# One VectorE instruction for both batches of a masked-score product, in a Mamba-2 layer on one Trainium2 core

## The chip, the cores and the metric

The kernel is one program on one core of one Trainium2 chip. The metric is the device time of an execution in microseconds (us). A core has TensorE (matmuls; its weight loads are listed apart as PEld), VectorE (DVE), ScalarE (ACT), GpSimd (POOL) and SyncE (SP), which here issues all transfers. Each engine works through its own queue in order, and semaphores tie the queues together.

## The reference, cut to what matters

Four batches of 256 tokens go through a Mamba-2 layer with 128 heads of 64 channels in 8 groups, beside a feed-forward layer, and then through a second, small layer. The change lies in the chunked scan (`_ssd`). Each output of a head is a masked, decayed attention over the positions before it:

```
dA = jnp.swapaxes(dtc, 2, 3) * A[None, None, :, None]
cs = jnp.cumsum(dA, axis=-1)
seg = cs[..., :, None] - cs[..., None, :]
Lmat = jnp.where(tri, jnp.exp(seg), 0.0)
xdt = xc * dtc[..., None]
scores = jnp.einsum('bclhn,bcshn->bchls', Cc, Bc) * Lmat
Ydiag = jnp.einsum('bchls,bcshp->bclhp', scores, xdt)
```

`Cc` and `Bc` are shared by the 16 heads of a group, so the bare scores are one matrix per batch and group; `Lmat`, the decay factors, is another for every head.

## The kernel before

The program first runs the feed-forward layer (to about 292 us), then a loop over 16 pairs, and from about 1735 us the second layer. A pair `d` is one of the 8 groups (`g`) with two of the four batches (`p`). A pair has ten steps `q`; step `q` projects one tile of 128 channels of x, B or C, and `c = q - 2` is the chunk of 128 output channels, that is two heads. Work on a chunk is spread over the following steps.

In step `q`, TensorE runs x_proj (12 matmuls, L1260), then from c=1 on: transposes of chunk c-1 (L1281), `gate` of chunk c (12 matmuls, L1270), out_product of chunk c-3 if there is one (12 matmuls, L1316) and `within` of chunk c-1 (16 matmuls of half the array's columns, eight per batch, L1303). `within` multiplies the masked scores E of chunk c-1 by x. Step 0 of the next pair has the transposes and `within` of chunk 7 and out_product of chunk 5, but no gate; step 3 (c=1) and step 4 (c=2) have gate and no out_product.

E comes about so: ScalarE raises the differences of the cumulative sums to decay factors (`decay`, L643; one half for each batch b), and VectorE multiplies them in place by the bare scores `cbm` (`scores`, L972, called a score product here: 768 elements a partition, two heads by 384). One such product stands for batch 0, one for batch 1. `within` waits for batch 0's product ahead of its first eight matmuls, and for batch 1's ahead of the other eight (`sc_done`).

VectorE's queue in a step of c >= 2 is written out by hand: y_sum and gated (the output of chunk c-2, L981 and L986), score product of c-1 for batch 0, tap 1 (L957; taps 1 to 3 are the causal convolution of this step's x_proj, tap 0 is ScalarE's, L623), low_y (L991), tap 2, score product of c-1 for batch 1, tap 3, gate (L976), silu (L963). The next x_proj waits for tap 3 (`conv_step`), as it overwrites the same bank. In step 3 (c=1) both products of chunk 0 stand side by side behind mean_square (L996), and ahead of the four sums that add the previous pair's output (`add_out`, L1002); these need the RMS factors, which GpSimd raises to the power -1/2 (L356) once mean_square is done. GpSimd otherwise splits weights into high and low parts (L325), masks csb (L352) and adds squares. In the pairs with odd d up to 13 it also splits the next group's weights of x and gate; these are called split pairs here.

Of the kernel before, what the change touches and what calls it, by code (L numbers as in the profile page):

```python
# [11 lines left out]
ALU = mybir.AluOpType  # L12
# [9 lines left out]
CT = GROUP // 128  # L22
# [4 lines left out]
SPAN = SEQ + SEQ // 2  # L27
# [15 lines left out]
def at_least(engine, sem, value):  # L43

    if not isinstance(value, int) or value > 0:
        engine.wait_ge(sem, value)


def program(nc, hid, in_wT, conv_par, norm_par, out_wT, dt_bias, neg_a, d_row, ln_w,
# [3 lines left out]
    with ctx:  # L53
# [15 lines left out]
        def at(name, offset, shape, dt=F32):  # L69
            return nc.alloc_sbuf_tensor_at(name, [128, *shape], dt, offset=arena_at + offset)  # L70
# [8 lines left out]
        E = at("E", LOOP + 12288, [2, 2, 2, SPAN])  # L79
# [6 lines left out]
        cbm = at("cbm", LOOP + 45056, [2, SPAN])  # L86
# [441 lines left out]
        def _(act):  # L528
# [84 lines left out]

            def copy_cb(d, b):
                act.wait_ge(S["cb_done"], 2 * d + b + 1)
                at_least(act, S["sc_done"], 2 * CT * d)
                nc.scalar.activation(cbm[:, b, :], PS[:, (BT, BY)[b], 0:SPAN], ACT.Copy).then_inc(S["cbm_ready"], 1)

            def first_tap(d, t):
# [165 lines left out]
        def _(dve):  # L785
# [90 lines left out]
            def ffn_half(half):  # L876
                dve.wait_ge(S["down_done"], 1 + half * FT + FT)
                tot = total[:, half * 4:half * 4 + 4, :]
                nc.vector.tensor_tensor(tot, tot, PS[:, 0:4, :], ALU.add).then_inc(S["ffn_in"], 1)
# [70 lines left out]
            def tap(d, t, k):  # L950

                if k == 1:
                    dve.wait_ge(S["id_done"], XT * d + t + 1)
                else:
                    dve.wait_ge(S["conv_step"], 3 * (XT * d + t) + k - 1)
                dst = acc[:, t % 2, :, k:]
                nc.vector.scalar_tensor_tensor(out=dst, in0=by_batch(PS[:, BX, :])[:, :, 0:SEQ - k], scalar=tap_par(d, t, 3 - k),  # L957
                                               in1=dst, op0=ALU.mult, op1=ALU.add).then_inc(S["conv_step"], 1)
# [4 lines left out]
                nc.vector.scalar_tensor_tensor(out=dst, in0=thc[:], scalar=1.0, in1=acc[:, t % 2].rearrange("p b t -> p (b t)"),  # L963
                                               op0=ALU.add, op1=ALU.mult).then_inc(S["silu_done"], 1)

            def scores(d, c, b):

                dve.wait_ge(S["exp_done"], 2 * (CT * d + c) + b + 1)
                if c == 0:
                    dve.wait_ge(S["cbm_ready"], 2 * d + b + 1)  # L970
                m = cbm[:, b, :].rearrange("p (a l) -> p a l", a=1).to_broadcast([128, 2, SPAN])
                nc.vector.tensor_tensor(E[:, c % 2, b], E[:, c % 2, b], m, ALU.mult).then_inc(S["sc_done"], 1)  # L972

            def gate(d, c):
                dve.wait_ge(S["gth_done"], CT * d + c + 1)
                nc.vector.scalar_tensor_tensor(out=sg[:, c % 2, :], in0=thg[:], scalar=1.0, in1=PS[:, BG, :], op0=ALU.add, op1=ALU.mult).then_inc(S["sg_ready"], 1)  # L976

            def y_sum(d, c):
                dve.wait_ge(S["y_mm"], CT * d + c + 1)
                w = par_all[:, d // 2, 5 * XT + CT + c:5 * XT + CT + c + 1]  # L980
                nc.vector.scalar_tensor_tensor(out=PS[:, BY, :], in0=xs[:, c % 2, :], scalar=w, in1=PS[:, BY, :], op0=ALU.mult, op1=ALU.add).then_inc(S["y_done"], 1)  # L981

            def gated(d, c):
                dve.wait_ge(S["y_done"], CT * d + c + 1)
                dve.wait_ge(S["sg_ready"], CT * d + c + 1)
                nc.vector.tensor_tensor(PS[:, BY, :], PS[:, BY, :], sg[:, c % 2, :], ALU.mult).then_inc(S["yg_done"], 1)  # L986

            def low_y(d, c):
                dve.wait_ge(S["sq_done"], CT * d + c + 1)
                w = par_all[:, d // 2, 5 * XT + c:5 * XT + c + 1]  # L990
                nc.vector.scalar_tensor_tensor(out=yn_lo[:, c % 2, :], in0=PS[:, BY, :], scalar=w, in1=yn_hi[:, c % 2, :].bitcast(F32),  # L991
                                               op0=ALU.mult, op1=ALU.subtract).then_inc(S["lo_done"], 1)

            def mean_square(d):
                dve.wait_ge(S["rms_mm"], d + 1)
                nc.vector.tensor_scalar(small[:, 18:22], PS[:, BT, RMS:RMS + 4], 1.0 / (4 * GROUP), EPS, ALU.mult, ALU.add).then_inc(S["ms_ready"], 1)  # L996
# [8 lines left out]
            def double(g, p, d):  # L1005

                after_first = not (isinstance(d, int) and d == 0)
                e, o = d - 1, 1 - p
                for q in range(XT):
                    c = q - 2  # L1010
                    if q == 0:
                        if after_first:
                            y_sum(e, CT - 2)
                            gated(e, CT - 2)
                            scores(e, CT - 1, 0)
                        tap(d, q, 1)
                        if after_first:
                            low_y(e, CT - 2)
                        tap(d, q, 2)
                        if after_first:  # L1020
                            scores(e, CT - 1, 1)
                        tap(d, q, 3)
                        if not after_first:
                            ffn_half(1)
                    elif q == 1:
                        if after_first:
                            y_sum(e, CT - 1)
                            gated(e, CT - 1)
                        tap(d, q, 1)
                        tap(d, q, 2)  # L1030
                        if after_first:
                            low_y(e, CT - 1)
                        tap(d, q, 3)
                        gate(d, 0)
                    elif c == 0:
                        for n in (1, 2, 3):
                            tap(d, q, n)
                    elif c == 1:
                        if after_first:
                            mean_square(e)  # L1040
                        scores(d, 0, 0)
                        scores(d, 0, 1)
                        if after_first:
                            add_out(o, e, 0)
                            add_out(o, e, 1)
                        tap(d, q, 1)
                        if after_first:
                            add_out(o, e, 2)
                        tap(d, q, 2)
                        if after_first:  # L1050
                            add_out(o, e, 3)
                        tap(d, q, 3)
                        gate(d, c)
                    else:
                        y_sum(d, c - 2)
                        gated(d, c - 2)
                        scores(d, c - 1, 0)
                        tap(d, q, 1)
                        low_y(d, c - 2)
                        tap(d, q, 2)  # L1060
                        scores(d, c - 1, 1)
                        tap(d, q, 3)
                        gate(d, c)
                    silu(d, q)
# [8 lines left out]
            e = PAIRS - 1  # L1073
            y_sum(e, CT - 2)
            gated(e, CT - 2)
            scores(e, CT - 1, 0)
            scores(e, CT - 1, 1)
            low_y(e, CT - 2)
            dve.wait_ge(S["o_added"], 4 * e)
            tile_statistics(0, TT // 2, S["bn2_done"])  # L1080
# [105 lines left out]
        def _(pe):  # L1186
# [107 lines left out]
            def within(d, c):  # L1294

                pe.wait_ge(S["xT_ready"], CT * d + c + 1)
                at_least(pe, S["lo_done"], CT * d + c)
                for b in range(2):
                    pe.wait_ge(S["sc_done"], 2 * (CT * d + c) + b + 1)
                    for s in range(2):  # L1300
                        for h in range(2):
                            rows = slice(64 * h, 64 * h + 64)
                            a = mm(PS[rows, BY, b * SEQ + s * 128:(b + 1) * SEQ], xT[:, c % 2, 2 * b + s, rows], E[:, c % 2, b, h, ROWS[s]],  # L1303
                                   start=s == 0, stop=s == 1, skip_group_check=True)
                a.then_inc(S["y_mm"], 1)
# [96 lines left out]
            for s in range(2):  # L1402
                for half in range(2):
                    for k in range(KT):
                        a = mm(PS[64 * half:64 * half + 64, 4 + s, 0:SEQ], win[:, k, :],
                               xn2T[:, k, half * HALF + s * SEQ:half * HALF + (s + 1) * SEQ], start=k == 0, stop=k == KT - 1)
# [25 lines left out]
            with pe.Fori(0, DEPTH) as l:  # L1432
# [20 lines left out]
                for n in range(4):  # L1453
# [6 lines left out]
                    for half in range(2):  # L1460
                        q = slice(64 * half, 64 * half + 64)
                        a = mm(PS[:, 2 + 4 * f + half, 0:SEQ], w1[q, f * 128:(f + 1) * 128], hv[q, s, :], start=True, stop=True)
                    a.then_inc(S["up_done"], 1)
                for s in range(2):
                    pe.wait_ge(S["hh_done"], 4 * l + 2 * s + 2)
                    for half in range(2):
                        for f in range(2):
                            a = mm(PS[64 * half:64 * half + 64, s, 0:SEQ], w2[:, f, :], ffh[:, s, f, half * SEQ:(half + 1) * SEQ],
                                   start=f == 0, stop=f == 1)
# [70 lines left out]
```

## Time and profile before

| | us |
|---|---|
| median of 3 executions (1923.14 to 1924.36) | 1923.43 |
| the profiled execution | 1922.79 |
| its span (first to last instruction) | 1921.0 |
| TensorE busy | 1831.7 (95%) |
| VectorE busy | 1360.1 (71%) |
| ScalarE busy | 1163.5 (61%) |
| GpSimd busy | 771.3 (40%) |
| score products, 256 of mean 1165 ns | 297.0 |

Busy time is time with an instruction under way. A profile row gives the start, the duration, the engine, the line, the operation with output and inputs, and in brackets how long the engine had been idle before and what ended that. Records of neighbouring instructions of one engine overlap a little: a tap of 0.74 us is followed by the next after 0.66.

### The profile page before, as it was taken

Reading aid. Unit: us, or ns where it says so; the run is one execution under the profiler, and the core shown is the slowest. Engines: PE = TensorE matmul, PEld = TensorE weight load, DVE = VectorE, ACT = ScalarE, POOL = GpSimd, SP = SyncE. Lnnn points to the kernel's source line nnn. Section 1 sums busy time; section 2 is a strip of 40 time slices with the busy share of each in tenths; the row PEclk is TensorE's granted clock in tenths of the full one; section 3 lists DMA queues with packets and bytes.
Section 4 is the critical chain, followed back from the end, with each engine's and each line's share of the span. In section 5 each row is a group of like instructions: output and inputs, shape, how many; then the busy total and the mean of one; then the engine's idle time right before and its main releaser. Section 6 shows DMA issues by size and latency. Waiting matters only on the chain.

```text
span 1921.0 us, 26936 instructions
## 1 busy us (share of the span) xinstructions
PE 1831.7 (95%) x9444; PEld 1407.7 (73%) x9444; DVE 1360.1 (71%) x1909; ACT 1163.5 (61%) x2394; POOL 771.3 (40%) x694
## 2 busy tenths in 40 slices
PE   7999999999999999999999999999999999995877
PEld 5767877778777777777777777777777777774343
DVE  6565447687778777876877687768777877774655
ACT  3434347676758676766676667667676867662231
POOL 4511233355236433633463356245534643232211
PEclk9999999999999999999999999999999999997888
DMA  4223442444234333423442444234323533222001
GB/s 135 89 82 115 143 142 88 127 128 136 83 121 144 104 105 129 146 88 114 136 149 75 122 138 147 67 127 141 123 83 121 157 97 98 88 77 81 1 0 44
DMA packets 172640, 205.95 MB, mean 107 GB/s; under 512 B 11617, under 2 KB 116449, under 8 KB 172386
## 3 DMA queue, kind: packets, MB, share of 16 engines
q1 hardware_dynamic: 172514, 204.32, 33.7%
q8 instruction: 73, 1.20, 0.3%
q14 instruction: 53, 0.43, 0.1%
HBM read 200.35 MB, written 3.93 MB: 106 GB/s over the span
## 4 chain that ended last, share of the span: by engine, by line
PE 74%; DVE 11%; issue 7%; ACT 4%; POOL 2%; DMA 1%; SPq 1%; POOLq 0%; DVEq 0%; ACTq 0%
PE PS L1260 21%; PE PS L1316 17%; PE PS L1270 14%; PE PS L1303 8%; PE PS L1231 6%; DVE acc L957 4%; PE PS L1242 3%; PE PS L1281 2%; DVE total L1002 2%; ACT acc L623 1%; DVE E L972 1%; POOL small L356 1%; POOL lstat L512 1%; DVE yn_lo L991 1%; PE PS L1291 1%
## 5 line engine op out<-in xcount | busy, mean ns | idle before, releaser
L957 DVE SCALAR_TENSOR_TENSOR acc<-PS,par_all,acc 128x510 f32<-128x510 f32 (+2 forms) x480 | 356.1, 742 | 206.5 <-ACT acc L623 204.6
L643 ACT ACTIVATE E<-csb,bias_t 128x256 f32<-128x256 f32 (+1 forms) x1024 | 381.1, 448 | 91.0 <-PE PS L1303 88.7
L325 POOL TENSOR_TENSOR wo_lo<-wo_raw,wo_hi 128x512 fp32r<-128x512 f32 x128 | 164.3, 1284 | 500.7 <-ACT wo_hi L667 500.7
L972 DVE TENSOR_TENSOR E<-E,cbm 128x768 f32<-128x768 f32 x256 | 297.0, 1165 | 0.0
L1260 PE MATMUL PS<-xn_hi,wx_hi 128*128 128x512 f32 x640 | 266.2, 416 | 5.2 <-DVE acc L957 5.2
L1260 PE MATMUL PS<-xn_lo,wx_hi 128*128 128x512 f32 x640 | 251.2, 393 | 0.0
L1260 PE MATMUL PS<-xn_hi,wx_lo 128*128 128x512 f32 x640 | 250.6, 392 | 0.0
L343 POOL TENSOR_TENSOR sqsum<-sqsum,sq 128x512 f32<-128x512 f32 x112 | 147.5, 1317 | 178.5 <-ACT sq L662 178.5
L1270 PE MATMUL PS<-xn_hi,wg_hi 128*128 128x512 f32 x512 | 210.3, 411 | 0.0
L1303 PE MATMUL PS<-E,xT 128*64 128x256 f32 (+1 forms) x2048 | 199.3, 334 | 8.1 <-DVE E L972 7.2
L1316 PE MATMUL PS<-wo_hi,yn_hi 128*128 128x512 f32 x512 | 203.3, 397 | 3.1 <-POOL wo_lo L325 3.1
L629 ACT ACTIVATE thc<-acc 128x512 f32<-128x512 f32 x160 | 101.1, 632 | 172.0 <-DVE acc L957 172.0
L1270 PE MATMUL PS<-xn_hi,wg_lo 128*128 128x512 f32 x512 | 200.4, 391 | 0.0
L1316 PE MATMUL PS<-wo_hi,yn_lo 128*128 128x512 f32 x512 | 200.0, 391 | 0.0
L1316 PE MATMUL PS<-wo_lo,yn_hi 128*128 128x512 f32 x512 | 199.8, 390 | 0.0
L1270 PE MATMUL PS<-xn_lo,wg_hi 128*128 128x512 f32 x512 | 199.1, 389 | 0.0
L1303 PEld LDWEIGHTS PS<-E,xT 128*64 128x64 f32 x2048 | 126.9, 136 | 95.2 <-issue 45.3
L623 ACT ACTIVATE acc<-PS,par_all 128x512 f32<-128x512 f32 x160 | 124.6, 779 | 109.1 <-PE PS L1260 108.5
L325 POOL TENSOR_TENSOR wx_lo<-wx_raw,wx_hi 128x512 fp32r<-128x512 f32 x80 | 107.5, 1344 | 160.4 <-ACT wx_hi L569 160.4
L981 DVE SCALAR_TENSOR_TENSOR PS<-xs,par_all,PS 128x512 f32<-128x512 f32 x128 | 96.4, 753 | 97.5 <-PE PS L1303 97.5
L352 POOL TENSOR_SCALAR_AFFINE_SELECT csb<-csb 128x1024 f32<-128x1024 f32 x128 | 141.4, 1105 | 41.7 <-DMA csb<-cs_rows 40.4
L1260 PEld LDWEIGHTS PS<-xn_hi,wx_hi 128*128 128x128 f32 x640 | 120.3, 188 | 48.8 <-issue 15.1
(169 smaller groups left out, 3388.3 us busy)
## 6 DMA issues: line engine op xcount, KB each, us to landing
csb<-cs_rows SPq DMA_DIRECT2D x128, 768.0 KB, 5.1
wo_raw<-out_wT_in SPq DMA_DIRECT2D x128, 256.0 KB, 2.7
wx_raw<-in_wT_in SPq DMA_DIRECT2D x80, 256.0 KB, 2.9
wg_raw<-in_wT_in SPq DMA_DIRECT2D x64, 256.0 KB, 2.9
xb_raw<-gate_wT_in SPq DMA_DIRECT2D x28, 256.0 KB, 3.0
xb_raw<-up_wT_in SPq DMA_DIRECT2D x28, 256.0 KB, 3.3
dw_raw<-down_wT_in SPq DMA_DIRECT2D x28, 256.0 KB, 2.6
out<-total SPq DMA_DIRECT2D x8, 256.0 KB, 2.1
```

What stands on the lines that cost most here:

```text
L325: nc.gpsimd.tensor_tensor(lo, value, hi.bitcast(F32), ALU.subtract).then_inc(done, 1)
L343: nc.gpsimd.tensor_tensor(sqsum[:], sqsum[:], sq[:], ALU.add).then_inc(S["sqs_done"], 1)
L352: nc.gpsimd.affine_select(own, own, [[0, 4], [0, 2], [1, 128]], ALU.is_ge, masked, base=0, channel_multiplier=-1).then_inc(S["cs_masked"], 1)
L623: nc.scalar.activation(acc[:, t % 2], by_batch(PS[:, BX, :]), ACT.Identity, bias=tap_par(d, t, 4), scale=tap_par(d, t, 3)).then_inc(S["id_ ...
L643: a = nc.scalar.activation(E[:, c % 2, b, h, ROWS[s]], csb[:, c % 2, h, b, ROWS[s]], ACT.Exp, bias=bias_t[:, 4 * (d % 2) + 2 * b + s, GH * ...
L957: nc.vector.scalar_tensor_tensor(out=dst, in0=by_batch(PS[:, BX, :])[:, :, 0:SEQ - k], scalar=tap_par(d, t, 3 - k), in1=dst, op0=ALU.mult, ...
L972: nc.vector.tensor_tensor(E[:, c % 2, b], E[:, c % 2, b], m, ALU.mult).then_inc(S["sc_done"], 1)
L1231: a = mm(PS[:, 4 + 2 * slot + u, :], xb[:, slot, hw, k, u * 128:(u + 1) * 128], (nx_hi, nx_lo)[hx][:, k, half * HALF:(half + 1) * HALF], s ...
L1260: a = mm(PS[:, BX, :], (wx_hi, wx_lo)[hw][:, t, k, :], (xn_hi, xn_lo)[hx][:, k, p * HALF:(p + 1) * HALF], start=k == 0 and n == 0, stop=k ...
L1270: a = mm(PS[:, BG, :], (wg_hi, wg_lo)[hw][:, c, k, :], (xn_hi, xn_lo)[hx][:, k, p * HALF:(p + 1) * HALF], start=k == 0 and n == 0, stop=k ...
L1303: a = mm(PS[rows, BY, b * SEQ + s * 128:(b + 1) * SEQ], xT[:, c % 2, 2 * b + s, rows], E[:, c % 2, b, h, ROWS[s]], start=s == 0, stop=s == ...
L1316: a = mm(PS[:, BO + j, :], (yn_hi, yn_lo)[hy][:, c % 2, j * 128:(j + 1) * 128], (wo_hi, wo_lo)[hw][:, c % 2, :], start=c == 0 and n == 0, ...
```

## The change

The two score products of a chunk become one instruction over 1536 elements a partition, at the place where the second one stood. It waits for the decay factors of both batches. TensorE waits once for it, ahead of all 16 matmuls. The counts of `sc_done` are halved everywhere.

```diff
-            def scores(d, c, b):
+            def scores(d, c):
-                dve.wait_ge(S["exp_done"], 2 * (CT * d + c) + b + 1)
+                dve.wait_ge(S["exp_done"], 2 * (CT * d + c) + 2)
                 if c == 0:
-                    dve.wait_ge(S["cbm_ready"], 2 * d + b + 1)
-                m = cbm[:, b, :].rearrange("p (a l) -> p a l", a=1).to_broadcast([128, 2, SPAN])
-                nc.vector.tensor_tensor(E[:, c % 2, b], E[:, c % 2, b], m, ALU.mult).then_inc(S["sc_done"], 1)
+                    dve.wait_ge(S["cbm_ready"], 2 * d + 2)
+                m = cbm[:].rearrange("p b (a l) -> p b a l", a=1).to_broadcast([128, 2, 2, SPAN])
+                nc.vector.tensor_tensor(E[:, c % 2], E[:, c % 2], m, ALU.mult).then_inc(S["sc_done"], 1)
...
                         y_sum(d, c - 2)
                         gated(d, c - 2)
-                        scores(d, c - 1, 0)
                         tap(d, q, 1)
                         low_y(d, c - 2)
                         tap(d, q, 2)
-                        scores(d, c - 1, 1)
+                        scores(d, c - 1)
                         tap(d, q, 3)
                         gate(d, c)
...
                 pe.wait_ge(S["xT_ready"], CT * d + c + 1)
                 at_least(pe, S["lo_done"], CT * d + c)
+                pe.wait_ge(S["sc_done"], CT * d + c + 1)
                 for b in range(2):
-                    pe.wait_ge(S["sc_done"], 2 * (CT * d + c) + b + 1)
                     for s in range(2):
```

The same is done in step 0 (`scores(e, CT - 1)` at the place of the second, between tap 2 and tap 3), in step 3 (one call for two, behind mean_square) and after the last pair (one for two, ahead of low_y). ScalarE's `copy_cb` waits for `CT * d` instead of `2 * CT * d`.

VectorE's queue in a step of c >= 2, before; steps 4 to 9 of every pair are like this, and step 0 has the same rows but for gate:

```order
L981 SCALAR_TENSOR_TENSOR PS<-xs,par_all,PS 128x512 [waits y_mm]
L986 TENSOR_TENSOR PS<-PS,sg 128x512 [waits sg_ready,y_done]
L972 TENSOR_TENSOR E<-E,cbm 128x768 [waits exp_done]
L957 SCALAR_TENSOR_TENSOR acc<-PS,par_all,acc 128x2x255 [waits id_done]
L991 SCALAR_TENSOR_TENSOR yn_lo<-PS,par_all,yn_hi 128x512 [waits sq_done]
L957 SCALAR_TENSOR_TENSOR acc<-PS,par_all,acc 128x2x254 [waits conv_step]
L972 TENSOR_TENSOR E<-E,cbm 128x768 [waits exp_done]
L957 SCALAR_TENSOR_TENSOR acc<-PS,par_all,acc 128x2x253 [waits conv_step]
```

and with the change:

```order
L981 SCALAR_TENSOR_TENSOR PS<-xs,par_all,PS 128x512 [waits y_mm]
L986 TENSOR_TENSOR PS<-PS,sg 128x512 [waits sg_ready,y_done]
L957 SCALAR_TENSOR_TENSOR acc<-PS,par_all,acc 128x2x255 [waits id_done]
L991 SCALAR_TENSOR_TENSOR yn_lo<-PS,par_all,yn_hi 128x512 [waits sq_done]
L957 SCALAR_TENSOR_TENSOR acc<-PS,par_all,acc 128x2x254 [waits conv_step]
L972 TENSOR_TENSOR E<-E,cbm 128x1536 [waits exp_done]
L957 SCALAR_TENSOR_TENSOR acc<-PS,par_all,acc 128x2x253 [waits conv_step]
```

Batch 0's product has moved behind low_y and tap 2, into batch 1's.

TensorE's queue at the end of step 4, from gate to the next x_proj, before (`E,xT` is `within`):

```order
L1270 MATMUL PS<-xn_hi,wg_lo 128x512
L1303 MATMUL PS<-E,xT 64x256 [waits sc_done,lo_done,xT_ready]
L1303 MATMUL PS<-E,xT 64x256
L1303 MATMUL PS<-E,xT 64x128 x2
L1303 MATMUL PS<-E,xT 64x256 [waits sc_done]
L1303 MATMUL PS<-E,xT 64x256
L1303 MATMUL PS<-E,xT 64x128 x2
L1260 MATMUL PS<-xn_hi,wx_hi 128x512 [waits wx_split,conv_step]
```

and with the change, whose lines are numbered four lower here:

```order
L1266 MATMUL PS<-xn_hi,wg_lo 128x512
L1299 MATMUL PS<-E,xT 64x256 [waits sc_done,lo_done,xT_ready]
L1299 MATMUL PS<-E,xT 64x256
L1299 MATMUL PS<-E,xT 64x128 x2
L1299 MATMUL PS<-E,xT 64x256 x2
L1299 MATMUL PS<-E,xT 64x128 x2
L1256 MATMUL PS<-xn_hi,wx_hi 128x512 [waits wx_split,conv_step]
```

The wait in the middle is gone, and the one ahead of the first matmul now stands for both batches.

## Rows read from the trace of the kernel before

**Rows 1.** Busy time (count): PE, PEld, DVE, ACT, POOL; clock, DMA, GB/s
```profile
400.00:1000.00 600.00, 596.60 (x3220) 468.19 (x3221) 462.10 (x614) 422.99 (x902) 288.81 (x226) 1.00 0.39 122
```
**Rows 2.** Timeline of a plain step (c=3): start, duration, engine, line, operation, count
```profile
1054.56 0.95 DVE L972 TENSOR_TENSOR E<-E,cbm 128x768 f32<-128x768 f32 x1
...
1057.56 1.52 PE L1303 MATMUL PS<-E,xT 128*64 128x256 f32 x16
...
1059.01 0.50 PE L1260 MATMUL PS<-xn_hi,wx_hi 128*128 128x512 f32 x1
```
**Rows 3.** Timeline of place B, the product of c=1 in step 4
```profile
1036.34 0.87 PE L1303 MATMUL PS<-E,xT 128*64 128x256 f32 x8
1036.56 0.95 DVE L972 TENSOR_TENSOR E<-E,cbm 128x768 f32<-128x768 f32 x1
...
1037.56 0.87 PE L1303 MATMUL PS<-E,xT 128*64 128x256 f32 x8 [0.35 <-DVE E L972]
...
1038.36 0.50 PE L1260 MATMUL PS<-xn_hi,wx_hi 128*128 128x512 f32 x1
```
**Rows 4.** Timeline of place B in a split pair
```profile
1127.77 0.95 DVE L972 TENSOR_TENSOR E<-E,cbm 128x768 f32<-128x768 f32 x1
...
1129.57 0.50 PE L1260 MATMUL PS<-xn_hi,wx_hi 128*128 128x512 f32 x1
```
**Rows 5.** Timeline of place A, the product of c=7 in step 0
```profile
1004.87 0.95 DVE L972 TENSOR_TENSOR E<-E,cbm 128x768 f32<-128x768 f32 x1
1005.16 1.59 PE L1303 MATMUL PS<-E,xT 128*64 128x256 f32 x16
...
1006.68 0.50 PE L1260 MATMUL PS<-xn_hi,wx_hi 128*128 128x512 f32 x1
```
**Rows 6.** Durations: L972 in ns (min/median/max), L1085 as busy us, mean ns
```profile
L972 DVE TENSOR_TENSOR E<-E,cbm x256: 945/950/1942, 295.4 to 1729.3; 128x768 f32<-128x768 f32 x128
...
L1085 DVE TENSOR_TENSOR lin_w<-lin_w,lin_mask 128x2048 f32<-128x2048 f32 x1 | 2.3, 2292 | 8.0 <-DMA bout_row<-bout_in 8.0
```
**Rows 7.** Timeline of place C, products of c=0 in step 3, with the power
```profile
1022.88 1.83 DVE L972 TENSOR_TENSOR E<-E,cbm 128x768 f32<-128x768 f32 x2
1023.05 1.67 POOL L356 TENSOR_TENSOR small<-small 128x4 f32<-128x4 f32 x1 [3.17 <-DVE small L996]
1024.82 1.41 DVE L1002 SCALAR_TENSOR_TENSOR total<-PS,small,total 128x512 f32<-128x512 f32 x2
...
1026.50 0.75 DVE L957 SCALAR_TENSOR_TENSOR acc<-PS,par_all,acc 128x510 f32<-128x510 f32 x1 [0.27 <-ACT acc L623]
...
1029.14 0.73 DVE L957 SCALAR_TENSOR_TENSOR acc<-PS,par_all,acc 128x506 f32<-128x506 f32 x1
...
1030.21 0.50 PE L1260 MATMUL PS<-xn_hi,wx_hi 128*128 128x512 f32 x1
```
**Rows 8.** What ended VectorE's idle time before the taps of L957: us, times
```profile
  ACT acc L623: 204.6, 152
```
**Rows 9.** Timeline of a product that meets a GpSimd pass over SBUF
```profile
1131.89 1.29 POOL L325 TENSOR_TENSOR wx_lo<-wx_raw,wx_hi 128x512 fp32r<-128x512 f32 x1
...
1132.07 1.93 DVE L972 TENSOR_TENSOR E<-E,cbm 128x768 f32<-128x768 f32 x1
```
**Rows 10.** GpSimd's power, ns (min/median/max); the shortest is outside the loop
```profile
L356 POOL TENSOR_TENSOR small<-small x16: 1022/1674/1739, 385.9 to 1747.1; 128x4 f32<-128x4 f32 x16
```
**Rows 11.** Timeline of place C, split pair: taps 1 and 3, x_proj
```profile
1117.57 0.74 DVE L957 SCALAR_TENSOR_TENSOR acc<-PS,par_all,acc 128x510 f32<-128x510 f32 x1
...
1120.20 0.74 DVE L957 SCALAR_TENSOR_TENSOR acc<-PS,par_all,acc 128x506 f32<-128x506 f32 x1
...
1121.08 0.50 PE L1260 MATMUL PS<-xn_hi,wx_hi 128*128 128x512 f32 x1
```
**Rows 12.** TensorE's stop in the first layer; busy time behind it
```profile
79.19 0.55 PE L1242 MATMUL PS<-dw_hi,h_hi 128*128 128x512 f32 x1 [1.83 <-DVE h_lo L867]
...
79.50:82.92 3.42, 3.42 (x9) 2.67 (x8) 3.29 (x5) 1.12 (x2) 0.00 (x0) 0.50 0.00 0
```

More of the change, by code:

```diff
@@ L615, in copy_cb @@
                 act.wait_ge(S["cb_done"], 2 * d + b + 1)
-                at_least(act, S["sc_done"], 2 * CT * d)
+                at_least(act, S["sc_done"], CT * d)
                 nc.scalar.activation(cbm[:, b, :], PS[:, (BT, BY)[b], 0:SPAN], ACT.Copy).then_inc(S["cbm_ready"], 1)
@@ L1014, in double @@
                             gated(e, CT - 2)
-                            scores(e, CT - 1, 0)
                         tap(d, q, 1)
@@ L1020, in double @@
                         if after_first:
-                            scores(e, CT - 1, 1)
+                            scores(e, CT - 1)
                         tap(d, q, 3)
@@ L1040, in double @@
                             mean_square(e)
-                        scores(d, 0, 0)
-                        scores(d, 0, 1)
+                        scores(d, 0)
                         if after_first:
@@ L1075, in _ @@
             gated(e, CT - 2)
-            scores(e, CT - 1, 0)
-            scores(e, CT - 1, 1)
+            scores(e, CT - 1)
             low_y(e, CT - 2)
```

## The prediction

> **What bounds the kernel now.** I read first the busy shares by stretch, then the timeline of single steps, then who waits for whom, each of VectorE, TensorE and GpSimd. Between 400 and 1000 us TensorE is busy 596.60 of 600 us at granted clock 1.00 (its full level, 2.4 GHz), VectorE 462.10 [rows 1]. So in the pair loop the end moves by what TensorE is made to wait, and by nothing else. The change touches only VectorE's queue and one TensorE wait, so each place where a score product stands is looked at for one thing: how long before `within` is it done?
>
> A plain step (c from 2 to 6, 80 of the 128 products) has room. The second product starts at 1054.56, `within` starts at 1057.56, and its 16 matmuls take 1.45 us, to the next x_proj at 1059.01 [rows 2]. The product is done 2.05 us before it is wanted.
>
> Place B, the product of c=1, one in each of the 16 pairs, has none. No out_product stands between gate and `within` there. `within` starts at 1036.34 on the first batch, the second batch's product starts only at 1036.56 and takes 0.95, TensorE sits idle 0.35 us and takes up the second eight matmuls at 1037.56, 0.05 after the product's end; x_proj follows at 1038.36 [rows 3]. In the pairs where the next group's weights are split it is 0.2 us later still: product at 1127.77, x_proj at 1129.57 [rows 4].
>
> Place A, the product of c=7 in step 0 of the next pair, 15 times (the last pair's is treated below), is just in time: no gate product stands there. `within` starts at 1005.16, the second product runs 1004.87 to 1005.82, and the second eight matmuls want it at about 5.9 [rows 5].
>
> **The change, part by part.** *Length of the new instruction.* A product of 768 elements takes 0.950 (median), one of 2048 elements with both inputs in SBUF 2.292 us [rows 6]. That is (2.292 - 0.950) / 1280 = 1.05 ns an element, so 1536 elements take 0.950 + 768 x 1.05 = 1.75 to 1.76; I take 1.75. Two in a row now take 1.83 [rows 7], so the merging itself saves 0.08 us of VectorE and nothing of TensorE.
>
> *Where it starts.* The first product leaves its place between `gated` and tap 1. Does tap 1 then come sooner, and the rest behind it? No: 152 of the 160 first taps follow an idle wait for ScalarE's first tap, 204.6 us in all [rows 8], and that one follows x_proj or the squares, not a product. So the merged product starts where the second one starts now, and what it frees is idle time.
>
> *Places A and B.* B: start 1036.56, end 1038.31, first matmul 0.05 later at 1038.36, 16 matmuls of 1.45 us plus 0.07 for starting from standstill (the second eight took 0.80 from 1037.56 to 1038.36 [rows 3], where a run without a stop gives eight 0.73), next x_proj at 1039.88 instead of 1038.36: 1.52 us. In the other pairs: 1127.77 + 1.75 + 0.05 + 1.52 = 1131.09 instead of 1129.57 [rows 4], again 1.52. A: 1004.87 + 1.75 + 0.05 + 1.52 = 1008.19 instead of 1006.68 [rows 5], 1.51. It is one rule: 0.80 for the longer product, 0.72 for eight matmuls that used to run under it. Tap 3 behind it comes 0.80 later, and ends some 0.8 us before the late x_proj that needs it, so it adds nothing. 31 x 1.52 = 47.1 us.
>
> What is late next? Behind place B all of VectorE and ScalarE is 0.8 late while TensorE is 1.5 late, so they are ahead of it and place c=2 has more room than before. A product that meets a GpSimd pass over SBUF stands still until that is through: 1132.07 to 1134.00 while GpSimd runs from 1131.89 to 1133.18 [rows 9], that is 0.82 after its end instead of 0.95 after the start. In seven pairs c=2 and c=3 meet such a pass. With 0.6 us for it the merged product takes up to 2.35, against 3.00 of lead in the plain step [rows 2]; these two steps have less lead, 1.7 and 2.5 us, but the earlier first product that stretched GpSimd's queue is gone and TensorE is 1.5 later. I take nothing for them, up to 7 x 0.7 = 5 us for the range.
>
> *Place C, c=0, both products already side by side.* They only become one instruction and `within` comes 4 us later. But GpSimd's power for the RMS factors is asked for while they run, and needs the way to SBUF. Alone it takes 1.022, in the loop 1.674 [rows 10]. It starts at 1023.05, the first product ends at 1023.84, the power ends at 1024.72: 0.88 after the first product, as it would if it read its four values between the two products (alone it has about 0.14 of start and 0.88 of work). With one product there is no between: it reads at 1024.63 and ends near 1025.51, 0.80 later. Then the two output sums that start at 1024.82 start at 1025.62, each holds VectorE 0.65, so tap 1 starts at 1026.93 instead of 1026.50, where it now waits 0.27 for ScalarE [rows 7]: 0.43 late. Tap 3 at 1029.57 ends at 1030.31, and x_proj, which needs it, moves from 1030.21 to 1030.36; the rest of the 0.43 reaches place B through tanh, y_sum and the first tap, and B's product sets TensorE there. So 0.43 in each of 8 pairs. In the seven pairs with weight splits tap 1 stands right behind the sums at 1117.57 with no idle time, tap 3 runs from 1120.20 to 1120.94 and x_proj starts at 1121.08 [rows 11]: there all 0.80 goes through by place B. 8 x 0.43 + 7 x 0.80 = 9.0 us. If the power doesn't need the gap this is 0.
>
> The Trainium skill, "SBUF — State Buffer", section Terms, says that the port pair which VectorE and GpSimd share is an exclusive lock, held for the full instruction, and the loser fully blocks. The products agree [rows 9]; the power doesn't, since the second product runs while the power is under way [rows 7]. By the rule to the letter the power would run its whole 1.02 behind the merged product, 0.94 later than now, and place C would cost 8 x 0.57 + 7 x 0.94 = 11.1 instead of 9.0.
>
> *The last pair.* Its two products of c=7 stand side by side, and `within` waits for low_y behind them: 0.08 us gained. TensorE's single wait for both batches is the stall already counted; ScalarE's copy of the masked scores waits for a value that is long reached, 0.
>
> **The sum.** 47.1 + 9.0 - 0.1 = 56.0. On the profiled execution (1922.79, of it 1921.0 span) this gives 1978.8; the median of the runs shown is 0.64 above that execution, so 1979.4. A measurement can tell about 0.2% (3.9 us) from no change.
>
> **Rivals.** 1: *The power doesn't need the gap*, for example because its end and the second product's end (1024.71 against 1024.72) coincide by a common cause. Then 1923.4 + 47.0 = 1970.4. For it: that coincidence. Against: the 0.88. Chance 0.24.
> 2: *The clock.* TensorE will stand still about 1.95 us at 16 places B (2.2 in the split pairs) and 1.5 at A; now the longest stop inside the loop is under 1 us. After a stop of 1.83 us behind sparse transposes the granted clock was 0.50 for 3.42 us, its level of 1.2 GHz [rows 12]; that costs 1.7 us of work. Against: the loop is dense on both sides of a stop. If half the places B fell: 8 x 1.7 = 14, 1993. Chance 0.08.
> 3: *VectorE hands the freed time on.* If the second place came forward by the 0.87 that the first product occupied, each of the 31 places would cost 0.65: 20 + 9 = 29, 1952. Against: the idle time before tap 1 [rows 8]. Chance 0.07, with all that comes back in part.
> 4: *The same, on the other side.* The first product sometimes occupies 1.84 (1.92 less 0.08). From 1.52 forward, places A and B no longer lose. If all 31 moved by 1.84 and place C were free: 31 x (1.52 - 1.84) = -10, 1913. It needs a queue without idle time ahead of tap 1, and every row says otherwise. Chance 0.02, and 0.02 for ending between, within 0.2%.
> 5: *The change isn't what it says*: that VectorE's instruction is split again or runs faster than an element a cycle. The order shows 1536 elements in one instruction; at twice the pace (0.95 long) A and B would cost 0.72 each, 22 us, 1945. Chance 0.02.
>
> **The numbers.** My case, 1979.4, has 0.55. From 1970.4 (rival 1), less 3 for products or restarts shorter than taken, to 1979.4 plus 5 for c=2 and c=3, 2 for the letter of the lock and a few falls of the clock: 1967 to 1990. That leaves out rivals 2 in part, 3, 4 and 5, under 0.2. Slower 0.96, same 0.02, faster 0.02.
>
> **What would show it.** Products of 1536 elements at 1.75; TensorE's idle time before `within` at c=1 and c=7 near 1.9 and 1.5 us, 31 times, owed to VectorE's product; no wait at c=2 to 7 of the same pair; the distance from one pair to the next up by 3.5 to 3.9 us; the power ending 0.8 later, and tap 3 of step 3 reaching x_proj. It would be wrong if tap 1 starts without idle time before it, if a merged product is under 1.6 us long, or if the granted clock falls inside the loop.

## The result

The changed kernel takes 1991.14 us (median of 4 executions, 1989.96 to 1992.55), the kernel before on the same chip 1923.29: ratio 1.0355, 95% interval 1.0338 to 1.0371, so 67.9 us slower. Forecast were 1979.4 and a range from 1967 to 1990. The sign and the three places where TensorE loses time were right; the sum was 12 us short, because it had no term for TensorE's clock, and the range ended 1 us too soon.

The profiled execution took 1990.13 us. Its page, busy time and the lines that changed most:

```profile
span 1988.3 us, 26792 instructions
...
PE 1840.2 (93%) x9444; PEld 1417.8 (71%) x9444; DVE 1305.9 (66%) x1781; ACT 1168.1 (59%) x2394; POOL 762.4 (38%) x694
...
L1299 PE MATMUL PS<-E,xT 128*64 128x256 f32 (+1 forms) x2048 | 204.7, 344 | 61.7 <-DVE E L972 61.3
...
L972 DVE TENSOR_TENSOR E<-E,cbm 128x1536 f32<-128x1536 f32 x128 | 232.3, 1815 | 0.0
```

VectorE has 54 us less to do. The products alone take 65 us less (297.0 before): some 20 because one instruction of 1.75 us replaces two of 0.95, and some 45 because 79 of the 256 products before were stretched by a GpSimd pass that they met, and only 18 of the 128 now. But TensorE now stands idle 61.3 us ahead of `within` (L1303 before, L1299 here) for the product. The product's own line says in how many places:

```profile
L972 DVE TENSOR_TENSOR E<-E,cbm x128: 1744/1748/2344, 296.7 to 1799.2; 128x1536 f32<-128x1536 f32 x128
...
  PE PS L1299: 61.3, 31
```

It takes 1.748 us (1.75 forecast), and 31 of 128 are waited for: 16 at place B and 15 at place A.

A plain step, against [rows 2]:

```profile
1093.15 1.75 DVE L972 TENSOR_TENSOR E<-E,cbm 128x1536 f32<-128x1536 f32 x1
1096.15 1.52 PE L1299 MATMUL PS<-E,xT 128*64 128x256 f32 x16
1097.60 0.50 PE L1256 MATMUL PS<-xn_hi,wx_hi 128*128 128x512 f32 x1
```

The start lies 3.00 us ahead of `within` as before, the product is done 1.25 us before it is wanted, and `within` doesn't wait.

Place A, against [rows 5], here in a pair where the product met a GpSimd pass and took 2.01:

```profile
1038.10 2.01 DVE L972 TENSOR_TENSOR E<-E,cbm 128x1536 f32<-128x1536 f32 x1
1040.03 0.73 DVE L957 SCALAR_TENSOR_TENSOR acc<-PS,par_all,acc 128x506 f32<-128x506 f32 x1
1040.25 1.52 PE L1299 MATMUL PS<-E,xT 128*64 128x256 f32 x16 [1.81 <-DVE E L972]
...
1041.70 0.50 PE L1256 MATMUL PS<-xn_hi,wx_hi 128*128 128x512 f32 x1
```

TensorE starts behind the product, its 16 matmuls take 1.45 us, and tap 3 is long done. From x_proj to x_proj, step 0 is 1.54 us longer in the usual pair (1.81 in this one), and 23.6 us over all 15.

Place B in a split pair, against [rows 4]:

```profile
1169.09 1.75 DVE L972 TENSOR_TENSOR E<-E,cbm 128x1536 f32<-128x1536 f32 x1
1170.75 0.73 DVE L957 SCALAR_TENSOR_TENSOR acc<-PS,par_all,acc 128x506 f32<-128x506 f32 x1
1170.98 1.52 PE L1299 MATMUL PS<-E,xT 128*64 128x256 f32 x16 [2.46 <-DVE E L972]
...
1172.43 0.50 PE L1256 MATMUL PS<-xn_hi,wx_hi 128*128 128x512 f32 x1
```

and place B in an even pair, against [rows 3]:

```profile
498.62 1.75 DVE L972 TENSOR_TENSOR E<-E,cbm 128x1536 f32<-128x1536 f32 x1
...
500.51 2.83 PE L1299 MATMUL PS<-E,xT 128*64 128x256 f32 x16 [2.30 <-DVE E L972]
...
503.27 0.80 PE L1256 MATMUL PS<-xn_hi,wx_hi 128*128 128x512 f32 x1
```

The wait is much the same (about 2.3 us in the even pairs, 2.45 in the split ones), but then 16 matmuls take 2.76 us from start to the next x_proj, not 1.45. The busy time by stretch says why (stretch; its length, busy time and count of PE, PEld, DVE, ACT, POOL; granted clock, DMA share, GB/s):

```profile
491.90:497.00 5.10, 5.05 (x26) 4.14 (x25) 3.05 (x6) 4.25 (x10) 0.00 (x0) 1.00 0.00 0
...
500.53:503.94 3.41, 3.41 (x18) 2.41 (x19) 2.33 (x4) 1.65 (x4) 1.26 (x1) 0.50 0.45 163
503.94:507.00 3.06, 3.06 (x17) 2.54 (x16) 0.89 (x2) 2.50 (x7) 0.84 (x1) 1.00 0.01 3
...
882.82:886.24 3.42, 3.42 (x19) 2.52 (x16) 2.50 (x5) 2.06 (x5) 1.27 (x1) 0.50 0.45 149
1073.97:1077.38 3.41, 3.41 (x18) 2.46 (x19) 2.38 (x4) 1.76 (x4) 1.26 (x1) 0.50 0.48 152
```

Behind the stop the granted clock falls to 0.50 (1.2 GHz) for 3.41 us and rises again. This happens eight times inside the pair loop, each time behind place B, in the pairs d = 2, 4, 6, 8, 10, 12, 14 and 15. In the kernel before it happened nowhere in this part of the loop. (One fall at 286 to 289 us, at the start of pair 0, stands in every kernel here and is left out of all counts.)

Place C, against [rows 7]:

```profile
1057.88 1.76 DVE L972 TENSOR_TENSOR E<-E,cbm 128x1536 f32<-128x1536 f32 x1
...
1058.05 2.47 POOL L356 TENSOR_TENSOR small<-small 128x4 f32<-128x4 f32 x1 [3.65 <-DVE small L996]
...
1060.63 1.41 DVE L1002 SCALAR_TENSOR_TENSOR total<-PS,small,total 128x512 f32<-128x512 f32 x2 [0.98 <-POOL small L356]
1061.95 0.74 DVE L957 SCALAR_TENSOR_TENSOR acc<-PS,par_all,acc 128x510 f32<-128x510 f32 x1
...
1064.58 0.73 DVE L957 SCALAR_TENSOR_TENSOR acc<-PS,par_all,acc 128x506 f32<-128x506 f32 x1
...
1065.37 0.50 PE L1256 MATMUL PS<-xn_hi,wx_hi 128*128 128x512 f32 x1
```

The power ends at 1060.52, 0.88 behind the product and 2.47 long instead of 1.67. VectorE, which before waited some 0.1 us for it in the usual pair, now waits 0.98 us, tap 1 follows the output sums directly, and tap 3 ends at 1065.31, just before the x_proj that needs it.

Comparing the two traces step by step (from one x_proj to the next, changed kernel less the kernel before) gives the whole account of the loop, in us:

| where | measured | forecast |
|---|---|---|
| A, step 0, 15 times | 23.6 | 22.8 |
| C, step 3, 15 times | 5.8 | 9.0 with what arrives at B |
| B, steps 4 and 5, 7 split pairs (1.62 each) | 11.3 | |
| B, steps 4 and 5, 7 even pairs and the last (3.42 each) | 27.4 | |
| B, pair 0 | 1.5 | 24.3 for all 16 |
| all other steps | 0.0 | 0 |
| sum | 69.6 | 56.1 |

The pair named 15 has no weight split and behaves like an even one. Pair 0 has no place A and a shorter stop at place B, 1.56 us. The forecast's -0.1 for the last pair lies behind the loop. The rest of the span, before and behind the loop, moved by -2.3 us, for which the runs show no cause.

### The profile page after: what moved, and what is told of

Read it like the earlier page. It is cut to its first block, busy times and chain, and to the rows that moved or that the text cites. A ratio compares the mean times of both kernels' runs of the same rounds, so it can differ in the third digit from the quotient of the medians.

```text
span 1988.3 us, 26792 instructions
## 1 busy us (share of the span) xinstructions
PE 1840.2 (93%) x9444; PEld 1417.8 (71%) x9444; DVE 1305.9 (66%) x1781; ACT 1168.1 (59%) x2394; POOL 762.4 (38%) x694
## 4 chain that ended last, share of the span: by engine, by line
PE 69%; DVE 15%; issue 7%; ACT 5%; POOL 3%; DMA 1%; SPq 1%; DVEq 0%; POOLq 0%; ACTq 0%
PE PS L1256 19%; PE PS L1312 14%; PE PS L1266 13%; PE PS L1299 9%; PE PS L1227 6%; DVE acc L957 5%; PE PS L1238 3%; DVE E L972 3%; DVE total L1002 2%; POOL small L356 2%; PE PS L1277 2%; ACT acc L623 2%; DVE yn_lo L991 1%; POOL lstat L512 1%; PE PS L1287 1%
## 5 line engine op out<-in xcount | busy, mean ns | idle before, releaser
L957 DVE SCALAR_TENSOR_TENSOR acc<-PS,par_all,acc 128x510 f32<-128x510 f32 (+2 forms) x480 | 355.5, 741 | 352.2 <-ACT acc L623 350.3
L1299 PE MATMUL PS<-E,xT 128*64 128x256 f32 (+1 forms) x2048 | 204.7, 344 | 61.7 <-DVE E L972 61.3
L1299 PEld LDWEIGHTS PS<-E,xT 128*64 128x64 f32 x2048 | 137.4, 141 | 144.3 <-issue 108.6
L972 DVE TENSOR_TENSOR E<-E,cbm 128x1536 f32<-128x1536 f32 x128 | 232.3, 1815 | 0.0
L1227 PE MATMUL PS<-nx_hi,xb 128*128 128x512 f32 x448 | 144.8, 395 | 5.6 <-DVE nx_lo L842 3.0
```

What stands on the lines that cost most here:

```text
L972: nc.vector.tensor_tensor(E[:, c % 2], E[:, c % 2], m, ALU.mult).then_inc(S["sc_done"], 1)
L1227: a = mm(PS[:, 4 + 2 * slot + u, :], xb[:, slot, hw, k, u * 128:(u + 1) * 128], (nx_hi, nx_lo)[hx][:, k, half * HALF:(half + 1) * HALF], s ...
```

## The experiments

All are built on the kernel before, with a list that says for each chunk whether its two products are one instruction at the place of the second, stay where they are, or stand both at the place of the second. Times are medians, with the kernel before measured on the same chip.

**Filling the stop.** In `within`, ahead of the wait for the product:

```diff
+                    if c == 1 and b == 0:
+                        pe.wait_ge(S["ffn_in"], 3)
+                        at_least(pe, S["o_added"], 4 * d)
+                        for i in range(8):
+                            mm(PS[:, BO, :], xn_hi[:, 0, 0:128], xn_hi[:, 0, 0:HALF], start=True, stop=True)
```

> The changed kernel, with eight extra matmuls of 512 columns (1.8 us at full clock, results thrown away, into a bank that is free there) that TensorE runs at place B (c=1) while it would stand still for the merged product. The product's arrival is untouched. Theory (the excess over the forecast is the clock: eight falls of the granted clock, each behind a stop of place B): no fall inside the loop, 8 x 1.67 = 13.4 us less than the changed kernel, near 1977.7. Rival (the 1.3 us that step 4 of the even pairs loses beyond the rest has another cause, a queue or the product): nothing changes, near 1991.

Measured: 1976.02 us, 15.1 below the changed kernel, where 13.4 was expected; ratio to the kernel before 1.0279 (1.0259 to 1.0299). Place B of the same kind of pair:

```profile
1069.00 2.08 PE L1322 MATMUL PS<-xn_hi 128*128 128x512 f32 x8
1069.47 1.75 DVE L991 TENSOR_TENSOR E<-E,cbm 128x1536 f32<-128x1536 f32 x1
...
1071.27 1.52 PE L1328 MATMUL PS<-E,xT 128*64 128x256 f32 x16 [0.19 <-DVE E L991]
...
1072.72 0.50 PE L1279 MATMUL PS<-xn_hi,wx_hi 128*128 128x512 f32 x1
```

The product is as late as before, and `within` begins when it did, but the 16 matmuls take 1.45 us again. Steps 4 and 5 of such a pair are now 1.73 us longer than in the kernel before, not 3.42. From 400 to 1750 us the granted clock stays at 1.00:

```profile
290.00:400.00 110.00, 105.87 (x552) 83.05 (x551) 73.44 (x94) 66.82 (x140) 37.30 (x29) 0.96 0.31 96
400.00:1750.00 1350.00, 1319.87 (x7078) 1036.82 (x7077) 938.78 (x1215) 907.20 (x1930) 585.04 (x466) 1.00 0.36 113
```

Two falls at the start of the loop are new (295.0 and 373.5). The first stands behind a stop of 1.86 us in step 3 of pair 0, which the changed kernel has too (1.78 us) and without a fall. The second stands behind the first place A, where the product met a GpSimd pass, took 2.47 us and stopped TensorE for 2.27. The profiled execution is 3.4 us above the median of the four, as much as two falls cost; whether the others had them isn't shown. So the stop of TensorE costs twice: its own length, and the clock behind it.

**Leaving one place at a time as it was.** The list for the chunks 0 to 7, where `o` is one instruction and `t` two at their old places:

```diff
-        MODE = "oooooooo"
+        MODE = "otoooooo"   two_at_B
+        MODE = "ooooooot"   two_at_A
+        MODE = "tooooooo"   two_at_C
```

> The changed kernel, but the chunk c=1 keeps two products at their old places. Theory: place B costs nothing (16 x 1.52 back), the clock no longer falls since the stops left are 1.5 us, places A and C stay: 1923.3 + 15 x 1.53 + 9.0 = 1955.3. Rival for the clock (a stop of 1.5 us is enough): falls stay, up to 1969. Rival for place C (no loss there): 1946.3.

> The changed kernel, but the chunk c=7 keeps two products at their old places. Theory: 15 x 1.53 us come back; B (24.3) and C (9.0) stay, so 1956.6 with no fall of the clock; the stops of place B are all there, but fall at other times, so between no and eight falls: 1956.6 to 1970. Rival (the stops at A are what the clock answers to): no fall at all and 1956.6.

> The changed kernel, but the chunk c=0 keeps its two products side by side. Theory (GpSimd's power reads between the two products): the power ends 0.88 us after the first product again, the output sums and tap 3 of step 3 come 0.8 us sooner, x_proj behind them stands where it stood before the change, and 9.0 us come back, 1991.1 - 9.0 = 1982.1 where the clock falls as often. Rival (the power is bound to the end of both products): nothing moves, 1991.

| kernel | us | ratio | falls in the loop | loop longer by | by places A + B + C + 1.7 a fall |
|---|---|---|---|---|---|
| changed | 1991.14 | 1.0355 | 8 | 69.6 | 23 + 24 + 9 + 14 = 70 |
| two at B | 1956.99 | 1.0182 | 0 | 34.4 | 23 + 0 + 9 + 0 = 32 |
| two at A | 1973.03 | 1.0268 | 9 | 49.5 | 0 + 24 + 9 + 15 = 48 |
| two at C | 1988.35 | 1.0352 | 13 | 68.8 | 23 + 24 + 0 + 22 = 69 |

The fall is priced at 3.42 less the 1.73 of `fill_B`, 1.7 us. The account holds to 2.4 us in all four. two_at_B came out near its forecast (1955.3). two_at_A lies 3 us above its range (1956.6 to 1970): it has nine falls where at most eight were allowed for, and its products at place A, two again, met GpSimd passes in some pairs and cost 2.0 us in sum. two_at_C was expected at 1982.1 and isn't near it. At first sight two_at_C says that place C costs nothing: the time differs from the changed kernel's by less than the interval (1.0327 to 1.0378). The trace says otherwise. Its place C is as in [rows 7] again:

```profile
1057.03 1.83 DVE L977 TENSOR_TENSOR E<-E,cbm 128x768 f32<-128x768 f32 x2
1057.19 1.67 POOL L362 TENSOR_TENSOR small<-small 128x4 f32<-128x4 f32 x1 [3.72 <-DVE small L1015]
...
1058.97 1.41 DVE L1021 SCALAR_TENSOR_TENSOR total<-PS,small,total 128x512 f32<-128x512 f32 x2
```

and step 3 is no longer than in the kernel before (0.00 to 0.03 us, and -0.26 in one pair). But the clock falls 13 times instead of 8, now in five of the seven split pairs too, and takes back what place C gives. Its stops at place B are even a little shorter than the changed kernel's, 2.02 us in the even pairs and 2.37 in the split ones. Here is one, in the split pair d = 3:

```profile
594.80:598.20 3.40, 3.40 (x18) 2.53 (x15) 2.72 (x5) 3.34 (x8) 2.12 (x2) 0.50 0.60 219
```

A clock that falls behind some stops and not behind others as long makes the difference of two times a poor measure of a part: that needs a run of the part alone.

**Place C alone**, chunk 0 as one instruction and the rest as before:

```diff
-        MODE = "tttttttt"
+        MODE = "ottttttt"
```

> The kernel before with one instruction for two at place C only (c=0, where they stood side by side already). Theory (the power reads in the gap between the two): 8 x 0.43 + 7 x 0.80 = 9.0 us slower, near 1931.5, the power ending 0.8 us later; no fall of the clock in the loop. Rival (the power is bound by the end of both, which merging brings forward by 0.08): same as before, 1922.5.

Measured: 1929.84 us, ratio 1.0031 (1.0018 to 1.0044), that is 3.5 to 8.5 us, where 9.0 was expected. The interval ends half a us short of the forecast. In its trace the loop is 8.7 us longer: in steps 3 to 5, 0.38 to 0.48 in an even pair and 0.75 to 0.82 in a split one (0.44 in d = 7). That is one execution of each kernel beside medians of several. There is no fall of the clock. The power and the output sums behind it, as in the changed kernel:

```profile
1026.79 1.76 DVE L991 TENSOR_TENSOR E<-E,cbm 128x1536 f32<-128x1536 f32 x1
1026.96 2.47 POOL L362 TENSOR_TENSOR small<-small 128x4 f32<-128x4 f32 x1 [3.18 <-DVE small L1015]
1029.54 1.41 DVE L1021 SCALAR_TENSOR_TENSOR total<-PS,small,total 128x512 f32<-128x512 f32 x2 [0.99 <-POOL small L362]
```

Merging two instructions that already stood side by side made the kernel slower, because GpSimd's power no longer gets through between the two: it ends 0.88 us behind the first product before, and 0.88 behind the merged one now.

**The place moved, nothing merged.** Both products of 768 elements one behind the other at the place of the second:

```diff
-        MODE = "oooooooo"
+        MODE = "ssssssss"
```

> The kernel before with the place moved and nothing merged: both products of 768 elements stand one behind the other at the place of the second, and the two waits of within stay. Theory (A and B cost what the batch 1 product's end moves, and the eight matmuls of batch 0 no longer lie under it only in part): the second product ends 0.87 us later than before, and 0.87 us is lost at each of 31 places, 27 us, near 1949.5; place C keeps its gap, and stops of TensorE are short enough (1.2 and 0.2 us) that the clock stays at its full level. Rival (merging, not the place, is what costs): near 1923.

Measured: 1949.93 us, ratio 1.0143 (1.0127 to 1.0158), 27.2 us slower than the kernel before (1922.72) where 27 was expected; 0.87 at A and 0.86 at B in the usual pair, no fall of the clock in the loop. Place B in an even pair:

```profile
1050.54 1.82 DVE L977 TENSOR_TENSOR E<-E,cbm 128x768 f32<-128x768 f32 x2
1051.64 1.65 PE L1323 MATMUL PS<-E,xT 128*64 128x256 f32 x16 [1.23 <-DVE E L977]
...
1053.21 0.50 PE L1279 MATMUL PS<-xn_hi,wx_hi 128*128 128x512 f32 x1
```

The stop is 1.23 us instead of 2.30, since batch 0's matmuls start under batch 1's product. The stops here are longer than the 1.2 and 0.2 us that were expected: some 1.6 us at place B of the split pairs (1.66 the longest) and 0.74 at place A of the usual pair. No fall stands behind any of them. So of the changed kernel's 68 us, 27 belong to the move, and about 41 to the merging itself: 31 x 0.65 = 20 for batch 0's matmuls that no longer lie under a product, 9 at place C and 14 for the clock, which only the longer stop brings down (they add up to 43, against 41 between the two times).

**The plain steps alone** (c = 2 to 5):

```diff
-        MODE = "tttttttt"
+        MODE = "ttoooott"
```

> The kernel before with one instruction for two in the plain steps only (c=2 to 5, 64 places); c=0, 1, 6 and 7 keep two at their old places. Theory (2 us of room there): no difference, 1922.5 within 0.2%. Rival (a product of 1.75 us also holds up GpSimd or ScalarE, and they TensorE): slower by some us.

Measured: 1921.45 us, ratio 0.9997 (0.9987 to 1.0006). Free, as expected. A small residue is there: c=2 and c=3 of the split pairs cost 0.20 us each pair (1.4 in all). In the changed kernel, where the stop of place B comes ahead of them, they cost nothing.

**The moment of the stops.** Eight extra matmuls once, ahead of the gate product of pair 1:

```diff
+                if d == 1 and c == 0:
+                    for i in range(8):
+                        mm(PS[:, BG, :], xn_hi[:, 0, 0:128], xn_hi[:, 0, 0:HALF], start=True, stop=True)
```

> The changed kernel with eight extra matmuls (1.8 us) once, ahead of the gate product of the second pair, results thrown away; all stops of TensorE stay, and everything behind that point comes 1.8 us later. Theory (a stop of 2.3 to 2.4 us at place B pulls the clock down or not depending on when it falls): the pairs whose place B is followed by a fall change, even ones to odd ones or to fewer, and the time is 1991.1 + 1.8 less 1.67 for each fall missing: 1980 to 1995. Rival (the even pairs' place B pulls the clock down by something that they do and the odd ones don't): the falls stay in the even pairs, 1993.

Measured: 1993.25 us; the trace has seven falls. Five are in the same pairs as before (2, 4, 6, 8, 10), then one in pair 13 and one in 15, none in 12 and 14. By itself this decides little: the shift of 1.8 us didn't move the first five. That even pairs aren't special is shown by two_at_C and two_at_A, where the clock falls in split pairs too (five and six of the seven), and here by pair 13. What singles out one stop of 2.3 us from another isn't settled by these runs.

**low_y ahead of tap 1**, on the changed kernel. In step 4, and in the same way in step 0:

```diff
                         scores(d, c - 1, 0)
+                        if c == 2:
+                            low_y(d, c - 2)
                         tap(d, q, 1)
-                        low_y(d, c - 2)
+                        if c != 2:
+                            low_y(d, c - 2)
                         tap(d, q, 2)
```

> The changed kernel with low_y moved ahead of tap 1 in step 4 and step 0. Theory (the loss at A and B is the arrival of the merged product, and the clock follows from the length of the stop): A loses 0.66 less, 15 x 0.87 = 13; B 9 x 0.86 + 7 x 1.2 = 16; C stays, 9; the stops at B are 1.6 to 2.1 us, so the falls are rarer than eight or gone: 1922.5 + 38 = 1960.5, up to 1967 with falls. Rival (the second place is set by something ahead of low_y): 1991.

Measured: 1966.15 us, ratio 1.0229 (1.0213 to 1.0244), 5.6 above the middle estimate and inside its end with falls. One fall is left (405.4, behind a stop of 1.90 us). Without it and place C's part, B cost 16 us in all as expected, though about 1.0 in every pair and not 0.86 and 1.2; at A the usual pair lost 1.01 instead of 0.87, and seven pairs lost more, up to 1.8. In these seven the product met a GpSimd pass (the mask of csb) and took 2.0 to 2.6 us. Place B:

```profile
1061.19 1.75 DVE L991 TENSOR_TENSOR E<-E,cbm 128x1536 f32<-128x1536 f32 x1
...
1063.09 1.52 PE L1325 MATMUL PS<-E,xT 128*64 128x256 f32 x16 [1.77 <-DVE E L991]
```

**The same move on the kernel before**, two products everywhere:

> The kernel before, products as they were, with low_y moved ahead of tap 1 in step 4 and in step 0, into VectorE's idle time there. Theory (TensorE's stop of 0.35 to 0.60 us at place B comes from the product of batch 1, which stands behind low_y): that product starts up to 0.66 us sooner, the stop goes in the even pairs (0.5 us each) and shrinks by 0.3 in the split pairs, place A gains 0.07: 9 x 0.5 + 7 x 0.3 + 1 = 7.6 us faster, near 1915. Rival (tap 1 is pushed back by low_y, and the rest with it): no gain, 1922.5.

Measured: 1913.75 us, ratio 0.9952 (0.9938 to 0.9965), 9.0 us faster; expected were 7.6. In the trace 7.3 of it lie in the loop: 0.5 in the even pairs' step 4, 0.17 to 0.20 in the split ones, 0.07 in step 0. Place B:

```profile
1033.47 0.95 DVE L977 TENSOR_TENSOR E<-E,cbm 128x768 f32<-128x768 f32 x1
...
1033.79 1.55 PE L1325 MATMUL PS<-E,xT 128*64 128x256 f32 x16
...
1035.27 0.50 PE L1281 MATMUL PS<-xn_hi,wx_hi 128*128 128x512 f32 x1
```

In [rows 3] the product started 0.22 us behind the first matmul of `within`; here it starts 0.32 ahead of it, and the 0.35 us of idle time is gone. This version beats both kernels.

**With the free merges added** (c = 2 to 5):

> low_y ahead of tap 1 in steps 4 and 0, and one instruction for two in the plain steps only (c=2 to 5). Theory: the plain steps are free either way, so this is early_low's time, 1913.7 within 0.2%. Rival (the merged products relieve GpSimd or ScalarE where they stretched each other): some us below 1913.7.

Measured: 1915.90 us, ratio 0.9972 (0.9961 to 0.9982). No better than without, as expected; the difference of the two ratios is within what their intervals allow for, and the 0.2 us of each split pair stands against it.

## Why the prediction was right and wrong

**The product's length and its start: right.** 1.748 us against 1.75. Tap 1 still follows an idle wait for ScalarE (145 of 160 times), so the merged product starts where the second one did; the freed time became idle time, 350 us of it instead of 205 ahead of the taps. Rivals 3, 4 and 5 fall with these two.

**Places A and B: right in number and size.** 31 waits; 1.54 at A in the usual pair, and at B, without what the clock adds, 1.6 in a split and 1.73 in an even pair, with place C's lateness in it (0.1 and 0.3 in `C_only`). `both_second` splits the 1.52 as worked out, 0.87 for the place and 0.65 for the merging. A is 0.8 us higher in the sum, 0.3 from 1.54 instead of 1.52 and most of the rest from d = 8 and 9, where the product met a GpSimd pass and took 2.01 and 2.13 us.

**Place C: right, and shown alone.** The power ends 0.88 behind the product in both kernels: [rows 7] and the row above. Rival 1 falls. The loop of C_only is 8.7 us longer against 9.0 worked out; the timed ratio gives 3.5 to 8.5, so 9.0 was at best slightly high. What the runs show is the power's end; that it reads its four values in between is the explanation that fits, and no row shows the reading itself. The rule of the Trainium skill ("SBUF — State Buffer", Terms: the shared port is locked for the full instruction) gave 0.94 for the power's delay; measured is 0.80 in every pair, and the measurement decides. For long passes this case's traces agree with the rule: in [rows 9] a product of 0.95 that starts under a GpSimd pass ends 0.82 us behind that pass.

**c=2 and c=3 of the split pairs: right to take nothing**; the bound of 5 us was generous, 1.4 is what they cost where no stop precedes them.

**The step that failed is the clock.** It stood as rival 2, with a chance of 0.08, no term in the sum and no more than "a few falls" in the 2 us that it shares in the range. The runs showed 8 falls of the granted clock to 0.50 behind place B, which cost 13.6 us (27.4 less 8 x 1.73, what such a pair costs in fill_B); by the prediction's own sign, a fall inside the loop, it was wrong. The price of one fall was right, 1.7 us. That the rival's "half the places B" gave the 8 was luck: the other kernels with such stops had 7, 9 and 13. The argument against the rival, a dense loop on both sides of the stop, was only words: no row showed a stop of that length in dense work, so nothing excluded it, and the one row near it, a stop of 1.83 us, spoke for it [rows 12]. Its bound from both sides, 0 to 16 falls, belonged into the range, which then reaches about 2006.

A second slip made the stop look shorter than it is: 2.3 and 2.45 us, not 1.95 and 2.2. Part of it is place C's lateness, which arrives at place B as idle time; with place C as before (two_at_C) the stops are 2.0 and 2.4, so the rest was read too short from the rows. Between 2.0 and 2.5 us the length alone isn't what decides, as two_at_C has the shorter stops and more falls.

## What to carry to other kernels

An instruction of an engine that has time to spare is still priced by when it ends: ask which consumer starts on its first half. Merging two operations takes away the moment between them and the early end of the first, and each of these may be in use, here by GpSimd and by TensorE. Where TensorE is the bound, a new stop of some two microseconds is to be counted with a fall of the clock behind it until a row shows otherwise, and can be checked cheaply by filling it with matmuls that nobody reads.

## What the runs showed of the hardware that had not been expected

- In the changed kernel 15 stops of TensorE at place B, of 2.30 to 2.46 us in otherwise dense work, brought eight falls to 1.2 GHz, each 3.41 us long and beginning between 0.3 us before the stop's end and 0.3 behind it. A fall cost about 1.7 us on top of the stop.
- From step 4 of pair 0 on, over the loops of all kernels here, TensorE's stops of 2.0 to 2.5 us had a fall at their end or within 1.2 us behind it in 38 of 64 cases, those of 1.90 to 1.94 us in one of nine (`after_early`), and those of 1.0 to 1.88 us in none of 114, `both_second`'s of up to 1.66 us among them. Where TensorE isn't dense, shorter ones had one too: 1.83 us in the first layer [rows 12], and 1.86 us in step 3 of pair 0 of `fill_B`, 8 us behind one of 3.2.
- Extra matmuls can make a kernel faster: 8 at each place B, 128 in all, took 15.1 us off the changed kernel.
- GpSimd's power on four values, asked for while the first of two adjoining VectorE products runs, ends 0.88 us behind that one and well before what one instruction in their place allows, and the second product isn't slowed: 0.95 us. With one product in place of the two it takes 0.80 us longer, in all 15 pairs of C_only.
